# Low halves of the first x on VectorE, the last attention summed in PSUM, the two-halves recurrence to step 59, and the output in PSUM

**Profiler page.** How to read it: one execution, slowest core, us unless ns; L and a number is a source line. 1 busy time by engine, 2 the same in 40 slices (tenths; PEclk the granted TensorE clock), 3 DMA queues, 4 the chain that set the end, 5 groups by cost and what they waited for, 6 DMA issues and landing times.

```text
span 324.4 us, 13959 instructions; the slowest of 8 cores (321.5 to 324.4 us)
## 1 busy us (share of the span) xinstructions
PE 293.9 (91%) x5724; PEld 230.6 (71%) x5724; DVE 245.3 (76%) x817; ACT 191.9 (59%) x424; POOL 158.1 (49%) x314
## 2 busy tenths in 40 slices
PE   0769998898999999999999999999999999999861
PEld 0556767566787778678888878868786878788750
DVE  4455988998899698987578997978778688656335
ACT  3476796977578755776556497476547564451111
POOL 3397248869777420866735666335243213152001
PEclk9999999999999999999999999999999999996555
DMA  6968754361423000101330010000000000000001
GB/s 169 263 202 232 265 182 109 110 223 51 138 63 103 5 2 5 54 5 51 106 103 8 6 53 7 32 26 4 5 7 3 4 2 3 4 2 4 4 3 65
DMA packets 8579, 21.75 MB, mean 67 GB/s; under 512 B 1474, under 2 KB 2626, under 8 KB 8516
## 3 DMA queue, kind: packets, MB, share of 16 engines
q1 hardware_dynamic: 8516, 20.86, 21.4%
HBM read 19.80 MB, written 0.52 MB: 63 GB/s over the span
## 4 chain that ended last, share of the span: by engine, by line
PE 79%; POOL 9%; DMA 3%; DVE 3%; issue 2%; ACT 2%; SPq 1%; DVEq 0%; POOLq 0%; ACTq 0%
PE p_v L573 8%; PE p_v L577 8%; PE p_v L576 8%; PE p_gates L770 6%; POOL xs_lo L506 5%; PE p_gates L788 5%; PE p_embed L573 5%; PE p_embed L576 5%; PE p_embed L577 5%; PE p_wide L644 3%; DMA xf<-in_x 3%; PE p_attn L684 3%; PE p_wide L573 3%; PE p_wide L577 3%; PE p_wide L576 3%
## 5 line engine op out<-in xcount | busy, mean ns | idle before, releaser
L506 POOL TENSOR_TENSOR xs_lo<-xf,xs_hi 128x256 f16<-128x256 f32 x96 | 67.5, 728 | 39.3 <-ACT xs_hi L857 39.2
L573 PE MATMUL p_embed<-tokw_hi,xs_hi 128*128 128x256 f16 x168 | 46.6, 278 | 13.5 <-DVE tokw_lo L953 8.9
L875 ACT ACTIVATE vn_hi<-p_v 128x512 f16<-128x512 f32 x64 | 37.9, 596 | 31.9 <-PE p_v L577 31.5
L953 DVE SCALAR_TENSOR_TENSOR vn_lo<-p_v,vn_hi 128x512 f16<-128x512 f32 x64 | 43.5, 683 | 10.0 <-ACT vn_hi L875 9.4
L573 PE MATMUL p_v<-vw_hi,zt_hi 128*128 128x512 f16 x128 | 48.5, 379 | 0.0
L577 PE MATMUL p_v<-vw_hi,zt_lo 128*128 128x512 f16 x128 | 48.5, 379 | 0.0
L576 PE MATMUL p_v<-vw_lo,zt_hi 128*128 128x512 f16 x128 | 48.5, 379 | 0.0
L577 PE MATMUL p_embed<-tokw_hi,xs_lo 128*128 128x256 f16 x168 | 46.6, 278 | 0.0
L576 PE MATMUL p_embed<-tokw_lo,xs_hi 128*128 128x256 f16 x168 | 46.6, 278 | 0.0
L857 ACT ACTIVATE xs_hi<-xf 128x768 f16<-128x768 f32 x32 | 26.9, 842 | 15.7 <-PE p_embed L577 9.1
L545 POOL TENSOR_TENSOR att_f<-att_f 128x128 f32<-128x128 f32 x32 | 15.4, 482 | 40.1 <-ACT att_f L909 39.8
(11 more groups left out here) (172 smaller groups left out, 986.3 us busy)
## 6 DMA issues: line engine op xcount, KB each, us to landing
xf<-in_x SPq DMA_DIRECT2D x32, 384.0 KB, 4.0
stage<-in_v_w SPq DMA_DIRECT2D x2, 512.0 KB, 10.2
hown<-h SPq DMA_DIRECT2D x64, 8.0 KB
stage<-in_q_w SPq DMA_DIRECT2D x2, 512.0 KB, 6.9
stage<-in_k_w SPq DMA_DIRECT2D x2, 512.0 KB, 10.0
stage<-in_out_w SPq DMA_DIRECT2D x2, 512.0 KB, 10.2
stage<-in_ffn_w SPq DMA_DIRECT2D x2, 512.0 KB, 5.3
stage<-in_rec_w SPq DMA_DIRECT2D x2, 512.0 KB, 5.6
```

The source lines that it names most:

```text
L506: low = pool.tensor_tensor(xs[1][:, p % XS, cut], xf[:, p % XB, cut], xs[0][:, p % XS, cut], ALU.subtract)
L573: first = pe.matmul(o, sh, mh, start=start, stop=False, skip_group_check=skip)
L875: act.activation(vn[0][:, p % VB, 512 * hf:512 * hf + 512], p_v[hf][:, :], ACT.Relu)._wait_ge(v_done[hf], p + 1).then_inc(v_hi[hf], 1)
L953: return dve.scalar_tensor_tensor(out=o, in0=src, scalar=scale, in1=hi, op0=op, op1=ALU.subtract)
```

**Starting point.**

| what | before |
|---|---|
| time, median | 324.79 us |
| the profiled execution's own time | 325.97 us |
| its span (slowest core) | 324.4 us |
| PE busy, share of the span | 293.9 us, 91% |
| DVE busy | 245.3 us, 76% |
| ACT busy | 191.9 us, 59% |
| POOL busy | 158.1 us, 49% |
| granted TensorE clock over the span, slowest core | 0.953 |

**Reference program.**

```python
# x: 64 images, 3x128x128; patches of 16x16: 64 tokens of 768 numbers
h = patches(x) @ W.T + b                          # embed: (64, 64, 256)
z = layernorm(h)
q, k, v = split(z @ W_qkv.T)                      # 16 heads of 64
dots = where(dots >= 6th largest of its row, q @ k.T / 16, lowest)
h = h + (softmax(dots) @ relu(v)) @ W_out.T + b_out
z = layernorm(h)
for t in range(64):                               # the scan runs over the images
    f, i = sigmoid(z[t] @ wf.T + c @ uf.T + bf), sigmoid(z[t] @ wi.T + c @ ui.T + bi)
    c = f * c + i * tanh(z[t] @ wc.T + c @ uc.T + bc)
out = h + tanh(z @ wo.T + c @ uo.T + bo)          # c of the last step
```

**Patch.**

- The low halves of pairs 0 to 2 are made on VectorE in one operation each (`low`), no longer on GpSimd in three. The embedding weights come in three pieces in place of two, and the loads are in a new order.
- `DIRECT` goes from 44 to 60: 16 more steps of the recurrence have 24 matmuls and a `sum`.
- For pairs 28 to 31 `attend` sums its three products in PSUM, and ScalarE and VectorE split the result from there; before, ScalarE copied it out and GpSimd added and split it.
- Output tiles 2 and 3 stay in the two PSUM banks of `values`; TensorE adds the state's part there too, and ScalarE takes the tanh from there. All last additions are on VectorE, and the last store is issued by ScalarE.
- All five orders are new.

```diff
-DIRECT = 44
+DIRECT = 60
+
+
+EARLY = 3
+
+
+LATE_ATTEND = 28
...
-WEIGHTS = ("tok0", "tok1", "v0", "v1", "q0", "q1", "k0", "k1", "out0", "out1", "ffn0", "ffn1", "rec0", "rec1")
-
-LOADS = ("x0 tok0 tok1 x1 v0 x2 tokb x3 x4 v1 x5 x6 own0 x7 own1 q0 q1 k0 k1 own2 x8 out0 out1 x9 own3 own4 own5 own6 "
-         "ffn0 x10 own7 ffn1 own8 rec0 x11 x12 own9 own10 rec1 x13 x14 x15 small x16 own11 x17 x18 x19 own12 x20 x21 "
-         "x22 own13 own14 x23 x24 own15 own16 own17 x25 x26 own18 x27 own19 own20 own21 x28 x29 own22 own23 own24 "
-         "own25 own26 x30 own27 own28 x31 own29 own30 own31")
+WEIGHTS = ("tok0", "tok1", "tok2", "v0", "v1", "q0", "q1", "k0", "k1", "out0", "out1", "ffn0", "ffn1", "rec0", "rec1")
+
+LOADS = ("x0 tok0 tok1 tok2 x1 x2 x3 tokb v0 x4 x5 v1 x6 q0 own0 own1 q1 x7 own2 k0 small k1 out0 x8 x9 out1 x10 ffn0 "
+         "x11 x12 x13 x14 own3 x15 own4 own5 ffn1 x16 own6 own7 rec0 x17 rec1 own8 x18 own9 x19 own10 x20 own11 x21 "
+         "own12 own13 own14 x22 x23 own15 x24 x25 own16 x26 own17 x27 x28 own18 own19 own20 own21 x29 own22 x30 own23 "
+         "own24 own25 own26 x31 own27 own28 own29 own30 own31")
...
-        "embed:0:0 embed:0:1 embed:0:2 embed:1:0 embed:1:1 embed:1:2 embed:2:0 embed:2:1 embed:2:2 turn:0 embed:3:0 "
...
+        "embed:0:0 embed:0:1 embed:0:2 embed:1:0 embed:1:1 embed:1:2 embed:2:0 embed:2:1 embed:2:2 embed:3:0 embed:3:1 "
+        "embed:3:2 turn:0 embed:4:0 embed:4:1 embed:4:2 embed:5:0 embed:5:1 embed:5:2 values:0:0 values:0:1 values:1:0 "
...
-        "start:50 recur:50 attend:29 outx:2 start:51 attend:30 recur:51 attend:31 project:6:0 start:52 project:6:1 "
-        "recur:52 lay:6 project:7:0 start:53 recur:53 project:7:1 lay:7 start:54 recur:54 turn_own:6 start:55 recur:55 "
-        "gates:7 start:56 turn_own:7 recur:56 outx:3 start:57 recur:57 gates:8 start:58 recur:58 start:59 recur:59 "
-        "start:60 recur:60 start:61 recur:61 start:62 recur:62 start:63 recur:63 state_out"
...
+        "outx:1 turnp:14 gates:6 start:48 recur:48 attend:28 start:49 recur:49 values:31:0 turnp:15 start:50 recur:50 "
+        "attend:29 values:31:1 start:51 recur:51 attend:30 project:6:0 start:52 recur:52 project:6:1 attend:31 lay:6 "
+        "start:53 recur:53 project:7:0 project:7:1 start:54 recur:54 lay:7 outx:2 start:55 recur:55 turn_own:6 gates:7 "
+        "start:56 recur:56 turn_own:7 start:57 recur:57 gates:8 start:58 recur:58 start:59 recur:59 outx:3 start:60 "
+        "recur:60 start:61 recur:61 start:62 recur:62 start:63 recur:63 state_out"
...
+OWN_BANK = (2, 3)
+LAST_TILES = (0, 1, 3, 2)
...
-                c = XC // 2
+                c = XC // 3
...
+        def lows_of(p):
+
+            return (first_x_lo, p + 1) if p < EARLY else (x_lo, SPLITS * (p - EARLY + 1))
...
+        def before_tanh(n):
+            return (p_v[n - OWN_BANK[0]] if n in OWN_BANK else wide(("outx", n)))[:, 0:DIM]
...
-            for n in range(1, TILES, 2):
-                pool.tensor_tensor(hown[:, n, :], xo[:, n, :], hown[:, n, :], ALU.add)._wait_ge(fin_tanh, n + 1).then_inc(fin_odd, 1)
...
+                if p >= LATE_ATTEND:
+                    for j in range(HP):
+                        last = mm3(p_att[:, j * 8 * OWN:j * 8 * OWN + 4 * OWN],
+                                   part(vn, lambda t: t[:, p % VB, j * P:(j + 1) * P]),
+                                   [pd[:, p // 2 % RB, s, p % 2, 32 * j:32 * j + 32] for s in range(2)], True, True,
+                                   ready=read_out(free) if j == 0 else None)
+                    last.then_inc(att_done, 1)
+                    return
...
             def outx(n):
-                take("outx", n)
-                o = wide(("outx", n))[:, 0:DIM]
-                pe.matmul(o, ones[:], rowb[:, GATES + DIM:BIASES], start=True, stop=False)._wait_ge(own_lo, LAST_IN[n] + 1)
+                apart = n in OWN_BANK
+                if apart:
+                    pe.wait_ge(v_lo[n - OWN_BANK[0]], PAIRS)
+                else:
+                    take("outx", n)
+                o = before_tanh(n)
+                pe.matmul(o, ones[:], rowb[:, GATES + DIM:BIASES], start=True, stop=False,
+                          skip_group_check=apart)._wait_ge(own_lo, LAST_IN[n] + 1)
                 for k in range(KD):
                     last = mm3(o, part(z2t, lambda t: t[:, n, k, :]), part(ffnw, lambda t: t[:, k, GATES:GATES + DIM]),
-                               False, k == KD - 1)
-                last.then_inc(outx_done, 1)
+                               False, k == KD - 1 and not apart, apart)
+                if not apart:
+                    last.then_inc(outx_done, 1)
...
             def state_out():
 
                 take("state_out")
-                o = wide(("state_out",))[:, 0:DIM]
-                for half, wgt in ((0, 0), (0, 1), (1, 0)):
-                    for k in range(KD):
-                        last = pe.matmul(o, state_rows[half][:, k, :], recw[wgt][:, k, GATES:GATES + DIM],
-                                         start=(half == wgt == k == 0), stop=(half == 1 and k == KD - 1))
-                        if k == 0 and wgt == 0:
-                            last._wait_ge(rows_ok, half + 1)
-                last.then_inc(last_done, 1)
+                for n, o in (None, wide(("state_out",))[:, 0:DIM]), *((n, before_tanh(n)) for n in OWN_BANK[::-1]):
+                    for half, wgt in ((0, 0), (0, 1), (1, 0)):
+                        for k in range(KD):
+                            last = pe.matmul(o, state_rows[half][:, k, :], recw[wgt][:, k, GATES:GATES + DIM],
+                                             start=n is None and half == wgt == k == 0, stop=half == 1 and k == KD - 1,
+                                             skip_group_check=n is not None)
+                            if n is None and k == 0 and wgt == 0:
+                                last._wait_ge(rows_ok, half + 1)
+                    last.then_inc(last_done, 1)
...
+        def summed_half(u):
+
+            return p_att[64 * u:64 * u + 64, :].rearrange("p (j s h r) -> p j s h r", j=HP, s=2, h=2)[:, :, 0, u, :]
...
+            def late_attend(p):
+                r = group_of(p)
+                at = 2 * OWN * (p - FIRST_OF[r])
+                if p == FIRST_OF[r]:
+                    act.wait_ge(project_done, r - 1)
+                for u in range(2):
+                    last = act.activation(att[0][64 * u:64 * u + 64, r % 2, :, at:at + 2 * OWN], summed_half(u), ACT.Copy,
+                                          scale=SA / (SW * SP))
+                    if u == 0:
+                        last._wait_ge(att_done, p + 1)
+                last.then_inc(late_hi, 1)
...
+            for at, n in enumerate(OWN_BANK[::-1]):
+                act.activation(xo[:, n, :], before_tanh(n), ACT.Tanh, scale=1 / SW)._wait_ge(last_done, at + 2).then_inc(fin_tanh, 1)
+            act.wait_ge(fin, TILES)
+            act.dma_start(out[LAST_TILES[-1] * P:(LAST_TILES[-1] + 1) * P, :], hown[:, LAST_TILES[-1], :]).then_inc(stored, 16)
...
+            def low(p):
+                dve.tensor_tensor(xs[1][:, p % XS, :], xf[:, p % XB, :], xs[0][:, p % XS, :], ALU.subtract
+                                  )._wait_ge(x_hi, p + 1).then_inc(first_x_lo, 1)
...
+            def late_attend(p):
+                r = group_of(p)
+                at = 2 * OWN * (p - FIRST_OF[r])
+                for u in range(2):
+                    hi, low = (t[64 * u:64 * u + 64, r % 2, :, at:at + 2 * OWN] for t in att)
+                    last = lo(low, summed_half(u), SA / (SW * SP), hi)
+                    if u == 0:
+                        last._wait_ge(late_hi, p - LATE_ATTEND + 1)
+                last.then_inc(late_lo, 1)
...
-            for n in range(TILES):
-                before_tanh = dve.scalar_tensor_tensor(out=xo[:, n, :], in0=wide(("state_out",))[:, 0:DIM], scalar=1 / SW,
-                                                       in1=xo[:, n, :], op0=ALU.mult, op1=ALU.add)
+            for n in range(OWN_BANK[0]):
+                into = dve.scalar_tensor_tensor(out=xo[:, n, :], in0=wide(("state_out",))[:, 0:DIM], scalar=1 / SW,
+                                                in1=xo[:, n, :], op0=ALU.mult, op1=ALU.add)
                 if n == 0:
-                    before_tanh._wait_ge(last_done, 1)
-                before_tanh.then_inc(fin_in, 1)
-            for n in range(0, TILES, 2):
-                dve.tensor_tensor(hown[:, n, :], xo[:, n, :], hown[:, n, :], ALU.add)._wait_ge(fin_tanh, n + 1).then_inc(fin_even, 1)
+                    into._wait_ge(last_done, 1)
+                into.then_inc(fin_in, 1)
+            for at, n in enumerate(LAST_TILES):
+                dve.tensor_tensor(hown[:, n, :], xo[:, n, :], hown[:, n, :], ALU.add)._wait_ge(fin_tanh, at + 1).then_inc(fin, 1)
...
```

(50 more changed lines are left out.)

**Effect.** Faster: a run takes 1.7% less time than it did.

The changed kernel took 320.53 us (median), and the kernel before, run beside it, 326.10 us: ratio 0.9832, 95% interval 0.9808 to 0.9855, 5.5 us faster. The prediction was 318.0 us against 324.79, a ratio of 0.979.

What follows compares the result with a forecast made beforehand. The prediction took TensorE to bound the kernel from about 24 to 290 us, and summed 324.8 - 3.3 - 3.5 - 0.5 + 0.5 to 318.0 us, with a range of 314.0 to 322.3 us.

Steps and rivals of the forecast that it cites:

- the 24-matmul steps: Recurrence steps 44 to 59: 12 matmuls fewer each, 0.32 us a step while TensorE is full to about 52; 3.5 us saved.
- the front: From 8 to 24 us: TensorE no longer waits for GpSimd's low halves and starts perhaps 1 us sooner; 3.3 us saved.
- the late attention: Before the last projections: GpSimd's three operations leave the way; perhaps 0.5 us saved.
- 0.5 us of loss for the orders: Whole kernel: 0.5 us added to the forecast time for imperfect filling.
- the output: At the end: four VectorE operations shrink to two, but twelve wide matmuls follow at half clock; even.
- The rival, an earlier fall of the clock: Clock falls 10 us or more earlier, wide matmuls double, value weights arrive late: 327 us; no chance of its own given.

**Why the prediction held in its range, and which steps of it failed.**

**The main cause.** The kernel is 5.5 us faster (320.53 against 326.10 us, ratio 0.9832), and the larger part of that hangs on the five new orders: they keep TensorE better supplied, and only within them did fewer matmuls pay. The new orders with the output in PSUM, but with the low halves back on GpSimd, the old late attention and 36 matmuls in steps 44 to 59, took 325.41 us against 328.85 for the kernel before on their chip, 3.4 us less. The 24-matmul steps put alone into the old orders made the kernel slower, 332.67 us against 328.85; in the new orders they are worth 1.9 us (step 43 to 63 in 45.2 us with them and 47.05 without). On the chip of the main result the 5.6 us between the mean spans are 2.4 us ahead of step 43, 2.6 us from step 43 to 63, and 0.6 us behind it, where the 2.4 us include the 1.46 us of one projection that the new order does ahead of step 43 and the old one behind it. Taken one by one, the 24-matmul steps gave 1.9 us, the front 0.6, the late attention 0.1 and the end 0.6; the 2.4 us that are left of the 5.6 fall to the orders, the embedding weights in thirds and the rest of the new load order, which no run takes apart. What shows the supply is TensorE from 40 to 60 us on core 3: busy 19.00 us where it had been 17.16, and 19.49 us in the run with the low halves back on GpSimd and the first value weight back in its place, so this is not the front's doing. A second comparison of the same two kernels gave 0.9850.

**The total was near by luck.** The prediction's range held, and TensorE's time is the price, as it said. But TensorE was not full from 24 us to 290 us in the kernel before: it idled 2.8 us from 40 to 60 us, and the new orders take 1.8 us of that back, which the prediction had not looked for. It counted 7.3 us from the front, the 24-matmul steps and the late attention, which brought 2.6 us, and it counted 0.5 us of loss for the orders, to which up to 2.4 us of gain fall, and nothing for the output, which brought 0.6. It forecast 318.0 us, 6.8 us less than 324.79; 5.5 us came, 1.7%, so of its two likely outcomes it was the one within 2% that came, to which it gave 0.43, and not the one over 2%, with 0.52. Giving the orders no gain in the sum is the step that failed most.

**The front, forecast at 3.3 us, is worth 0.6.** The prediction took GpSimd's 3.4 us of waits as if TensorE had got them back for good. TensorE did get its lead: it is busy 15.2 of the 16 us from 8 to 24, where it was 11.4, and its first matmul starts 0.8 us sooner, near the 1 us forecast. But from 24 to 40 us it is busy 13.38 of 16 us on core 3, where it had been full, so 2.6 of the 3.8 us are given back. The DMA share there is 0.97 from 16 to 24 us and 0.94 from 24 to 32 us, and ScalarE waits 1.80 us for the query weights while the copy that TensorE needs next stands behind them. So the lead runs into data that isn't there. With the low halves and the first value weight put back, pair 3 came 1.5 us later but step 43 only 0.6 us later (265.75 against 265.18 us, one chip). The operation itself did what was expected of it: one of 0.96 us on VectorE in place of three that take 1.93 us on GpSimd. The Trainium skill, in "Trainium Architecture — The Big Picture", section "The five engines, in one table", says that GpSimd is two times slower than VectorE at streaming elementwise work; by these two durations the trace agrees.

**The 24-matmul steps up to 59, forecast at 3.5 us, are worth 1.9, and mostly in the other stretch.** The prediction counted 0.32 us a step for the steps up to about 52, while TensorE is full, and nothing behind; by that rule the nine steps make 2.9 us, so the 3.5 was high already. With 36 matmuls put back into steps 44 to 59 of the changed kernel, steps 43 to 52 take only 0.6 us more and steps 52 to 63 1.2 us more. Up to 52 the matmuls taken out leave gaps: from 264 to 288 us TensorE was busy 23.20 of 24 us with the change and 23.97 without, and the waits named there, 0.4 us for the state and 0.2 us for a value, are for VectorE. That is 0.8 of the 2.3 us that are missing; where the rest goes is open. Behind 52, projections and gates still fill part of the time (from 290 to 294 us core 3 was busy 4.00 of 4 us with 36 matmuls and 3.27 with 24), so the pitch counts there, against the forecast. Where nothing fills, the prediction was right: the steps from 57 to 59 of core 3 are 1.88 and 1.87 us apart with the `sum`, and the steps without it that nothing disturbs are 1.86 apart in both kernels.

**The late attention, forecast at 0.5 us, is worth about 0.1.** With it put back on GpSimd and all else new the steps took the same 45.1 us, 0.1 us less than in the change, and the stretch behind step 63 0.20 to 0.27 us more. With 36 matmuls in steps 44 to 59 and the old front the same part seemed worth 0.9 us, so its worth hangs on what else fills the stretch.

**The output, forecast as even, gained 0.6 us** in the mean of the cores (8.50 to 7.92 us behind the tanh of step 63) and 0.3 us on core 3, and not by the arithmetic. On core 3 the last addition ends 5.86 us behind that tanh, where it had been 5.60: with twelve more wide matmuls at half clock it came out a little worse than even. The last store then took 2.1 us to the end and not 2.7. Three stores leave by SyncE earlier and the last by ScalarE; that this is the reason was not tried apart.

**The rival, an earlier fall of the clock, came true by time and not by the work.** Read in windows of 1 us, the granted clock falls from the full level to the half at 286.4 us in the mean of the cores, where it had been 291.3, and on core 3 at 285.5 where it had been 293.9. But the steps come earlier too: in both kernels the fall is 0.3 us behind the tanh of step 52 in the mean. The last 512-wide matmul of the values starts at 282.1 us on core 3, ahead of the fall (283.0 in the kernel before), so the matmuls that a half clock would have doubled were over.

**Open.** How much of the gain lies ahead of step 43 depends on the chip: with the new orders kept to step 43 and all behind it old, the kernel took 325.95 us against 331.43, and step 43 alone came 4.3 us earlier, 3.8 us on the four cores with the fuller clock; with them kept to step 30 and all behind it old, on another chip, about 1 us was left once a wait of 1.8 us, at the place where new and old orders meet, is taken off. Which single displacement in the orders brings it wasn't tried.

**What to carry to other kernels.**

Count the work taken from a full engine only where the engine stays full once it is gone: look for what each step waits for next, and for what stands in the queue to fill that wait. An edit that shortens a chain by a dependency on another engine must be tried together with an order made for it; alone it turned here from 1.9 us of gain to 3.8 us of loss. A lead at a front that waits for its data is mostly given back: 3.8 us of it were worth 0.6 here.

**What the runs showed of the hardware.**

The same kernel before took 326.1, 328.85, 326.37 and 331.43 us in four comparisons; the changed one was timed in two of them, at 320.53 and 321.70 us. On the last of those chips the profile of the kernel before shows a granted clock of 0.85 from 16 to 40 us and 0.95 to 0.96 from there to 200 us on core 3. From the first to the forty-third step it took 171.3 to 172.4 us on cores 0 to 3, which were granted 0.96 to 0.97 from 100 to 200 us, and 169.3 to 170.3 us on cores 4 to 7, which had 1.00. In several runs the rows show the same low value over a stretch, 0.81, in pairs of cores or more. The Trainium skill, in "TensorE: Matmul & The Clock Gate", section "Seeing it yourself", describes a peak-current limiter that takes a whole die to 13/16 of the clock, 0.8125. The value agrees; the reach does not always: with the new orders kept to step 43, cores 0 to 3 were granted 0.83 to 0.84 from 16 to 40 us, cores 4 and 5 0.98 and cores 6 and 7 1.00.

That the new orders suffer less from it was not expected. On that chip step 43 came at 265.4 us in the mean with them, near the 264.5 to 265.5 us of the changed kernel in two profiles that show no 0.81, while in the kernel before it came at 269.7 us and not at 265.4. The low clock was not free for them either: cores 0 to 3 reached step 43 at 266.8 us and cores 4 to 7 at 264.0. A part of the difference is that the low clock ended sooner: from 60 to 200 us core 3 was granted 1.00 with the new orders and 0.95 to 0.96 in the kernel before, with nearly the same busy time (99.7 and 99.9 of the last 100 us). Why it did stays open.
